# Selective scan: a re-ordered front, B rows spread in pairs, and the second half's step sizes and rows made inside the loop

**Profile.** The page is one execution under the profiler, slowest core; times in us unless marked ns, Lnnn a source line. Parts: engine busy times, 40 slices in busy tenths (PEclk is TensorE's granted clock), DMA queues, the critical chain, the costliest instruction groups (busy, mean ns, idle before and its releaser), DMA issues. The chain is left out here.

```text
span 1771.6 us, 16496 instructions
## 1 busy us (share of the span) xinstructions
PE 1544.0 (87%) x5247; PEld 844.3 (48%) x5258; DVE 1222.8 (69%) x1999; ACT 870.5 (49%) x1581; POOL 350.7 (20%) x224
## 2 busy tenths in 40 slices
PE   5997788788889999997999999766878887899998
PEld 2565355367644434443455555323323332457776
DVE  7586567343436627668888988577689999756665
ACT  5554245344322303337888888445655543324443
POOL 1000431331001101100000000000049967213331
PEclk8998999986779999999999999875979999999999
DMA  2002764260030000022111121101000000111110
GB/s 81 1 1 83 250 225 168 75 119 1 1 144 0 0 1 14 1 73 71 31 41 58 51 48 41 66 20 68 10 0 1 1 0 0 41 30 51 51 51 24
DMA packets 45852, 88.22 MB, mean 50 GB/s; under 512 B 10082, under 2 KB 27445, under 8 KB 43463
## 3 DMA queue, kind: packets, MB, share of 16 engines
q1 hardware_dynamic: 40678, 61.48, 11.9%
q0 software_dynamic: 5088, 25.69, 4.2%
HBM read 70.49 MB, written 7.22 MB: 44 GB/s over the span
## 5 line engine op out<-in xcount | busy, mean ns | idle before, releaser
L2920 POOL TENSOR_TENSOR s_bu<-s_rep,s_du 128x1024 f32<-128x1024 f32 x64 | 150.6, 2353 | 586.5 <-ACT s_rep L2819 537.2
L2761 DVE TENSOR_TENSOR_SCAN s_bu<-bank,s_bu 128x1024 f32<-128x1024 f32 x64 | 146.0, 2281 | 10.3 <-ACT bank L2828 9.7
L159 PE MATMUL bank<-e_xs,e_wsp 128*128 128x512 f32 x528 | 127.7, 391 | 0.7 <-issue 0.7
L3011 PE MATMUL bank<-s_bu,ident 128*128 128x512 f32 x256 | 125.4, 613 | 0.7 <-DVE s_dl L2719 0.2
L2828 ACT ACTIVATE bank<-s_dl,s_an 128x510 f32<-128x510 f32 x128 | 83.0, 683 | 72.2 <-DVE s_bu L2761 72.2
L159 PEld LDWEIGHTS bank<-e_xs,e_wsp 128*128 128x128 f32 x528 | 99.0, 188 | 22.8 <-issue 1.9
L159 PE MATMUL bank<-r_am,r_b 128*128 128x512 f32 x240 | 106.0, 593 | 1.4 <-DVE r_am L1716 1.4
L159 PE MATMUL bank<-conditioned,g_wqk 128*128 128x512 f32 x160 | 79.3, 621 | 4.1 <-ACT g_th L2216 3.8
L1774 ACT ACTIVATE r_sl<-bank 128x512 f32<-128x512 f32 x28 | 16.7, 597 | 133.1 <-PE bank L159 133.0
L1788 POOL TENSOR_TENSOR r_ys<-r_y,r_y 128x512 f32<-128x512 f32 x14 | 21.0, 1501 | 307.6 <-DVE r_y L1728 307.6
L3118 DVE TENSOR_TENSOR e_s<-e_s,bank 128x512 f32<-128x512 f32 (+1 forms) x50 | 34.3, 687 | 68.8 <-ACT e_s L3250 68.7
(11 more groups left out here) (506 smaller groups left out, 3583.3 us busy)
## 6 DMA issues: line engine op xcount, KB each, us to landing
g_turn<-g_q SPq DMA_DIRECT2D x64, 128.0 KB, 2.3
e_wgu<-in_e_gu SPq DMA_DIRECT2D x22, 256.0 KB, 2.6
b_vw<-b_values SPq DMA_DIRECT2D x48, 64.0 KB, 3.2
e_wd<-in_e_down SPq DMA_DIRECT2D x22, 128.0 KB, 2.5
r_w<-in_r_w SPq DMA_DIRECT2D x3, 896.0 KB, 8.2
g_wqk<-in_g_qk SPq DMA_DIRECT2D x4, 640.0 KB, 3.9
g_wgv<-in_g_gv SPq DMA_DIRECT2D x4, 640.0 KB, 4.6
g_wo<-in_g_wo SPq DMA_DIRECT2D x4, 512.0 KB, 3.5
```

Source lines behind the costliest of these rows:

```text
L159: last = e.matmul(out, lhs, rhs, start=start and n == 0, stop=stop and n == len(pairs) - 1, skip_group_check=True)
L2761: e.tensor_tensor_scan(b, flat(k.pairs[n % 2][:, :, :]), b, 0.0, ALU.mult, ALU.add).then_inc(k["s_scanned"].up(), 1)
L2920: e.tensor_tensor(m.bu[n % m.NBU][:, :, :], m.rep[:, 2 * np:2 * np + 2, :], m.du[:, et, half(h)].unsqueeze(1).to_broadcast([P, 2, HALF]), ...
L3011: summed = e.matmul(banks[6][:, :], k.ident[:, :], m.bu[(n - 1) % m.NBU][:, i, :], start=np == 0 and i == 0, stop=np == m.NP - 1 and i == ...
```

**Timings so far.**

| what | value |
| --- | --- |
| time, median of 3 runs | 1771.95 us (1767.76 to 1772.95) |
| time of the profiled execution | 1772.82 us |
| span of the profiled execution | 1771.6 us |
| busy over the span: PE, DVE, ACT, POOL | 87%, 69%, 49%, 20% |
| 1284 to 1300 us of the span: busy DVE, granted TensorE clock | 12.92 of 16.00 us, 0.56 |
| 1300 to 1320 us: busy DVE, granted TensorE clock | 15.16 of 20.00 us, 0.75 |
| 1360 to 1400 us: busy DVE, POOL, granted TensorE clock | 39.79 and 40.00 of 40.00 us, 1.00 |

**Reference program.**

```python
xn = x * jax.lax.rsqrt(jnp.mean(x * x, axis=-1, keepdims=True) + EPS) * norm_w
skip = xn @ W_skip.T
u = xn @ W_in.T
uc = jax.lax.conv_general_dilated(u.transpose(0, 2, 1), conv_w, (1,), [(DC - 1, 0)], dimension_numbers=('NCH', 'OIH', 'NCH'), feature_group_count=E)
u = jax.nn.silu(uc.transpose(0, 2, 1) + conv_b)
delta = jax.nn.softplus(u @ Wd1.T @ Wd2.T + bd2)
Bt = u @ WB.T
Ct = u @ WC.T
A = -jnp.exp(A_log)

def step(h, inps):
    d_l, b_l, c_l, u_l = inps
    h = jnp.exp(d_l[..., None] * A) * h + (d_l * u_l)[..., None] * b_l[:, None, :]
    y_l = jnp.einsum('ben,bn->be', h, c_l)
    return (h, y_l)
...
y = (y + u * W_D) * jax.nn.silu(skip)
return y @ W_out.T
```

**Patch.** The front is put in another order on TensorE and ScalarE: silu of the first half stands between the taps of the second, and the first small projection ahead of the last input projection. The first eight rows of B are spread two at a time into banks 6 and 7 and copied out by one instruction. Three of the four products `s_du` of the first half are made ahead of the loop. For the second half, `raw`, the positive part, the softplus and the splitting of the rows into three parts leave VectorE and the beginning of the loop: ScalarE (`positive`, copies) and GpSimd (subtractions) do them between jobs 8 and 32. The skip projections and gates are put later in the loop. An unused set of tiles (`s_up`) is dropped.

```diff
-    SKIP = [4, 6, 8, 10, 17, 19, 21, 23]
-    OUT = [6, 9, 11, 13, 20, 22, 24, 26]
-    GATE = [8, 11, 22, 24, 26, 28, 30, 32]
+    SKIP = [5, 7, 16, 19, 33, 35, 49, 52]
+    OUT = [7, 10, 19, 22, 35, 38, 52, 55]
+    GATE = [8, 12, 21, 25, 37, 40, 54, 57]
+    RAW, ABS = [10, 12, 13, 14], [12, 14, 15, 16]
+    STEP = [23, 24, 27, 28, 29, 30, 31, 32]
...
+    for h in range(NH):
+        for et in range(ET):
+            selective_conv(k, e, h, et)
     for et in range(ET):
-        selective_conv(k, e, 0, et)
-    for et in range(ET):
-        selective_conv(k, e, 1, et)
-    for et in range(ET):
-        selective_positive(k, e, 0, et)
-    selective_rows(k, e, 0)
+        selective_positive(k, e, et)
+    selective_rows(k, e)
...
+    for et in range(1, 3):
+        e.wait_ge(*k["s_delta"].at(et + 1))
+        e.tensor_tensor(m.du[:, et, half(0)], m.dl[:, et, half(0)], m.u[:, et, half(0)], ALU.mult).then_inc(k["s_du"].up(), 1)
...
         if n == 0:
-            for et in range(2):
-                selective_positive(k, e, 1, et)
-            selective_rows(k, e, 1)
-        if n == 1:
-            for et in range(2, ET):
-                selective_positive(k, e, 1, et)
-        if 2 <= n < 5:
-            et = n - 1
-            e.wait_ge(*k["s_delta"].at(et + 1))
-            e.tensor_tensor(m.du[:, et, half(0)], m.dl[:, et, half(0)], m.u[:, et, half(0)], ALU.mult).then_inc(k["s_du"].up(), 1)
+            e.wait_ge(*k["s_delta"].at(4))
+            e.tensor_tensor(m.du[:, 3, half(0)], m.dl[:, 3, half(0)], m.u[:, 3, half(0)], ALU.mult).then_inc(k["s_du"].up(), 1)
...
-        if n in (42, 46):
-            selective_add(k, e, 0, (n - 42) // 4)
+        if n in (44, 48):
+            selective_add(k, e, 0, (n - 44) // 4)
...
+    def tap(h, et):
+        e.wait_ge(*k["s_in"].at(4 * h + et + 1))
+        e.activation(m.u[:, et, half(h)], banks[4 * h + et][:, :], ACT.Identity, scale=k.vcol("s_conv", et * 4 + 3),
+                     bias=k.vcol("s_conv_b", et)).then_inc(k["s_in_out"].up(), 1)
...
+    def positive(et):
+        e.activation(m.dl[:, et, half(1)], banks[7][:, :], ACT.Relu, bias=k.vcol("s_bd2", et)).then_inc(k["s_late_positive"].up(), 1)
...
+    def pair_out(p):
+        e.wait_ge(*k["s_spread_b"].at(2 * p + 2))
+        e.copy(m.rep[:, 2 * p:2 * p + 2, :], k.pairs[3][:, :, :]).then_inc(k["s_rep"].up(2), 2)
...
-    for h in range(NH):
-        for et in range(ET):
-            e.wait_ge(*k["s_in"].at(4 * h + et + 1))
-            e.activation(m.u[:, et, half(h)], banks[4 * h + et][:, :], ACT.Identity, scale=k.vcol("s_conv", et * 4 + 3),
-                         bias=k.vcol("s_conv_b", et)).then_inc(k["s_in_out"].up(), 1)
     for et in range(ET):
-        silu(0, et)
+        tap(0, et)
+    silu(0, 0)
+    silu(0, 1)
+    tap(1, 0)
+    tap(1, 1)
+    silu(0, 2)
+    tap(1, 2)
+    silu(0, 3)
     low_out(0)
+    tap(1, 3)
+    silu(1, 0)
+    silu(1, 1)
+    absolute(0, 0)
+    absolute(0, 1)
+    silu(1, 2)
+    absolute(0, 2)
+    absolute(0, 3)
+    silu(1, 3)
     for et in range(ET):
-        absolute(0, et)
-    for et in range(ET):
-        silu(1, et)
+        softplus_exp(0, et)
     e.wait_ge(*k["load_s"].at(96))
     e.activation(m.an[:, :, :], m.an[:, :, :], ACT.Exp).then_inc(k["s_rates"].up(), 1)
-    for et in range(ET):
-        softplus_exp(0, et)
...
     softplus_log(0)
     low_out(1)
-    spread_out(0)
-    spread_out(1)
+    pair_out(0)
     e.wait_ge(*k["s_rates_ready"].at(1))
     decays(0)
-    absolute(1, 0)
-    absolute(1, 1)
+    pair_out(1)
     decays(1)
...
-    for et in range(ET):
-        e.activation(m.diag[:, et, :], k.ident[:, :], ACT.Copy, scale=k.vcol("s_wd", et)).then_inc(k["s_diag"].up(), 1)
-    for r in range(4, 8):
-        spread_out(r)
+    e.wait_ge(*k["s_bc"].at(2))
+    e.copy(m.rest[1][:, :], banks[4][0:2 * N, :]).then_inc(k["s_late_rows"].up(), 1)
+    pair_out(2)
     for n in range(len(m.JOBS)):
         if n >= 2:
             decays(n)
-        if 5 <= n < 9:
-            softplus_exp(1, n - 5)
-        if n == 10:
+        if n == 2:
+            pair_out(3)
+            for et in range(ET):
+                e.activation(m.diag[:, et, :], k.ident[:, :], ACT.Copy, scale=k.vcol("s_wd", et)).then_inc(k["s_diag"].up(), 1)
+        if 3 <= n < 7:
+            spread_out(2 * n + 2)
+            spread_out(2 * n + 3)
+        if n == 8:
+            e.wait_ge(*k["s_late_rows"].at(1))
+            e.copy(m.bc3[0:2 * N, half(1)], m.rest[1][:, :]).then_inc(k["s_late_high"].up(), 1)
+        if n == 17:
+            e.wait_ge(*k["s_late_rest"].at(1))
+            e.copy(m.middle[1][:, :], m.rest[1][:, :]).then_inc(k["s_late_middle"].up(), 1)
+            e.copy(m.bc3[2 * N:4 * N, half(1)], m.rest[1][:, :]).then_inc(k["s_late_middle"].up(), 1)
+        if n == 22:
+            e.wait_ge(*k["s_late_rest"].at(2))
+            e.copy(m.bc3[4 * N:6 * N, half(1)], m.rest[1][:, :]).then_inc(k["s_rows_late"].up(), 1)
+        if n in m.ABS:
+            absolute(1, m.ABS.index(n))
+            positive(m.ABS.index(n))
+        if n in (16, 17):
+            softplus_exp(1, 2 * (n - 16))
+            softplus_exp(1, 2 * (n - 16) + 1)
+        if n == 18:
             softplus_log(1)
-        if 1 <= n < 5:
-            spread_out(2 * n + 6)
-            spread_out(2 * n + 7)
         if n in m.OUT:
...
     for n, (h, et, np) in enumerate(m.JOBS):
-        if 14 <= n < 22:
-            x, o = (n - 14) // 2, m.dl[:, (n - 14) // 2, half(1)]
-            if n % 2 == 0:
+        if n == 13:
+            e.wait_ge(*k["s_late_high"].at(1))
+            e.tensor_tensor(m.rest[1][:, :], m.rest[1][:, :], m.bc3[0:2 * N, half(1)], ALU.subtract).then_inc(k["s_late_rest"].up(), 1)
+        if n == 19:
+            e.wait_ge(*k["s_late_middle"].at(2))
+            e.tensor_tensor(m.rest[1][:, :], m.rest[1][:, :], m.middle[1][:, :], ALU.subtract).then_inc(k["s_late_rest"].up(), 1)
+        if n in m.STEP:
+            x, o = m.STEP.index(n) // 2, m.dl[:, m.STEP.index(n) // 2, half(1)]
+            if m.STEP.index(n) % 2 == 0:
                 e.wait_ge(*k["s_log"].at(4 if x else 3))
-                e.wait_ge(*k["s_positive"].at(4 + x + 1))
+                e.wait_ge(*k["s_late_positive"].at(x + 1))
                 e.tensor_tensor(o, o, m.sp[:, x, half(1)], ALU.add).then_inc(k["s_delta"].up(), 1)
             else:
...
     def spread_b(r):
         if r >= 16:
-            e.wait_ge(*k["s_skip_out"].at(8))
-            e.wait_ge(*k["s_rows_ready"].at(2))
-        if r:
-            e.wait_ge(*k["s_rep"].at(r))
+            e.wait_ge(*k["s_skip_out"].at(4))
+            e.wait_ge(*k["s_rows_late"].at(1))
+        e.wait_ge(*k["s_rep"].at(r))
         x = r % 16
         mm(e, banks[7][:, :], [(m.pick3[:, x:x + 1].to_broadcast([6 * N, P]), m.bc3[:, half(r // 16)])]).then_inc(k["s_spread_b"].up(), 1)
+
+    def spread_pair(p):
+        if p:
+            e.wait_ge(*k["s_rep"].at(2 * p))
+        for i in range(2):
+            x = 2 * p + i
+            last = e.matmul(banks[6 + i][:, :], m.pick3[:, x:x + 1].to_broadcast([6 * N, P]), m.bc3[:, half(0)], start=True, stop=True, skip_group_check=True)
+        last.then_inc(k["s_spread_b"].up(2), 2)
...
     def low(h):
-        e.wait_ge(*k["s_u"].at(4 * h + 4))
-        mm(e, banks[5 if h else 0][:, :], [(m.wd1[:, x, :], m.u[:, x, half(h)]) for x in range(ET)]).then_inc(k["s_low"].up(), 1)
+        if h:
+            e.wait_ge(*k["s_conv"].at(18))
+        for x in range(ET):
+            e.wait_ge(*k["s_u"].at(4 * h + x + 1))
+            last = e.matmul(banks[5 if h else 0][:, :], m.wd1[:, x, :], m.u[:, x, half(h)], start=x == 0, stop=x == ET - 1, skip_group_check=True)
+        last.then_inc(k["s_low"].up(), 1)
 
     def rows(h):
-        if h == 0:
-            e.wait_ge(*k["s_conv"].at(15))
-        mm(e, banks[4 + 2 * h][0:2 * N, :], [(m.wbc[:, x, :], m.u[:, x, half(h)]) for x in range(ET)]).then_inc(k["s_bc"].up(), 1)
+        mm(e, banks[4][0:2 * N, :], [(m.wbc[:, x, :], m.u[:, x, half(h)]) for x in range(ET)]).then_inc(k["s_bc"].up(), 1)
...
     for h in range(NH):
         e.wait_ge(*k["normed"].at(6 + h + 1))
-        for et in range(ET):
-            mm(e, banks[4 * h + et][:, :], [(m.win[:, c, tile(et)], k.XC[:, c, half(h)]) for c in range(CT)]).then_inc(k["s_in"].up(), 1)
+        for et in range(ET - h):
+            inner(h, et)
     e.wait_ge(*k["load_s"].at(96))
-    e.wait_ge(*k["s_in_out"].at(8))
     low(0)
+    inner(1, ET - 1)
+    e.wait_ge(*k["s_low_out"].at(1))
     for et in range(ET):
         raw(0, et)
+    e.wait_ge(*k["s_conv"].at(15))
     rows(0)
     low(1)
+    e.wait_ge(*k["s_rows_ready"].at(1))
+    e.wait_ge(*k["s_conv"].at(24))
+    spread_pair(0)
     rows(1)
-    e.wait_ge(*k["s_rows_ready"].at(1))
-    spread_b(0)
-    spread_b(1)
-    raw(1, 0)
-    raw(1, 1)
-    spread_b(2)
-    spread_b(3)
-    raw(1, 2)
-    raw(1, 3)
-    for r in range(4, 8):
-        spread_b(r)
+    spread_pair(1)
```

(116 more changed lines are left out.)

**Effect.** Run time went down by 0.77%.

The changed kernel takes 1758.66 us (median of 4 runs, 1756.34 to 1758.86), the kernel before 1769.95 us on the same chip; the ratio is 0.9923, with a 95% interval of 0.99 to 0.9946. By the ratio that is 13.6 us less (1 - 0.9923, times 1769.95), and by the interval 9.6 to 17.7 us; the two medians alone differ by 11.3 us. The profiled execution has a span of 1757.6 us, 14.0 us less than before.

What follows compares the result with a forecast made beforehand. The prediction took the selective scan to be bound by a serial front, then by VectorE. Savings of 8 us (front) and 11 us (start of the loop), less 3 us, gave 16 us, about 1756 us, range 1745 to 1767.

Steps and rivals of the forecast that it cites:

- 8 us of front: Before the first scan: the first small projection is copied out near 1255.5 to 1256.5, not 1264.16; about 8 us saved.
- I count 11 of the 17 us: First to sixth scan: 34.4 us where five jobs need 17.5; 11 us saved, limited by TensorE's clock and copies of B.
- I take 3 us off: In the loop: ScalarE and GpSimd get second-half work, some decays come late; 3 us of the gain lost.
- The rival of the prediction: 58 jobs: ScalarE, waiting for late projections, holds back decays; 3.49 to 3.90 us each, 24 us, about 1777; slower given 0.06.

**Why the prediction was right in sum and wrong in two terms.**

The forecast was 1756 us, 16 us less, from 8 us of front, 11 us at the start of the loop and 3 us given back in the loop; measured were 1758.66 us and 13.6 us (interval 9.6 to 17.7). Direction and sum held, and so did the two sources of the gain; two terms were off by about 6 us each and cancelled, so that the sum came out so close is luck.

The main cause of the gain is the start of the loop. Between the first and the sixth scan the changed kernel needs 17.6 us where the kernel before needed 34.4, so 16.8 us went. The larger part, 10.3 us, is work that VectorE no longer does there, and the rest is waiting. These are some of its lines in the kernel before, between the first and the sixth scan:

```profile
1286.15 1.39 DVE L2711 TENSOR_SCALAR s_dl<-bank,vecs 128x512 f32<-128x512 f32 x2
...
1288.87 1.93 DVE L2699 CAST s_middle<-s_rest 32x512 bf16<-32x512 f32 x1
...
1300.84 2.29 DVE L2761 TENSOR_TENSOR_SCAN s_bu<-bank,s_bu 128x1024 f32<-128x1024 f32 x1 [0.96 <-ACT bank L2828]
...
1305.97 2.29 DVE L2761 TENSOR_TENSOR_SCAN s_bu<-bank,s_bu 128x1024 f32<-128x1024 f32 x1 [1.13 <-ACT bank L2828]
1308.18 2.23 DVE L2772 TENSOR_TENSOR s_du<-s_dl,s_u 128x512 f32<-128x512 f32 x1
```

There the ten instructions for the second half's positive parts and rows took 7.4 us, the two products `s_du` that now stand ahead of the first scan 2.9 us, and VectorE was idle for 7.7 us (2.78 us ahead of the first multiplication, 4.96 us ahead of three scans), against 1.25 us in the changed kernel; together these are the 16.8 us. With ten instructions of the same sizes put back on VectorE, for which nobody waited, the five jobs took 29.2 us again, 11.6 more, and with a wait of TensorE on them 27.7 us, 10.0 more; some 2 us of either is idle time that comes with them, and in the first the instructions were slower than the original ones (9.7 us). Spreading rows of B in pairs is worth 3.9 us more, nearly all of it waiting: with single rows the five jobs took 21.6 us. If the two add up, 1 to 3 us are left over; the two products moved ahead of the loop are as large, but were not put back.

The front was forecast right. With its new order alone the kernel took 0.9951 of the time before (interval 0.9935 to 0.9968), and the first scan came 7.3 us sooner after the first convolution; in the changed kernel 8.6 us sooner, against 8 forecast.

The step that failed first: "I count 11 of the 17 us", because TensorE's clock might stay low and the copies of B would pace GpSimd. All of the 17 us came. The granted clock was low again, but for a shorter time; the windows of the changed kernel behind scan 0 (columns: stretch and its length in us, busy us of PE, PEld, DVE, ACT and POOL with counts, granted TensorE clock, DMA share, GB/s):

```profile
1276.00:1290.00 14.00, 9.96 (x22) 3.07 (x20) 12.76 (x8) 9.58 (x18) 9.39 (x4) 0.63 0.00 1
1290.00:1310.00 20.00, 15.64 (x44) 6.38 (x42) 16.82 (x10) 11.27 (x20) 13.99 (x7) 1.00 0.00 0
```

Before, the first 16 us of the loop had 0.56 and the next 20 us 0.75. The copies of B hardly paced the loop any more: VectorE idled for TensorE 0.87 us ahead of one multiplication and for GpSimd 0.38 us ahead of one scan in these jobs, no more. The term was too small by 5.8 us.

The step that failed second: "I take 3 us off" for the work moved to ScalarE and GpSimd. The 58 jobs behind the sixth scan cost 9.2 us more (211.7 against 202.5 us). Decays and inputs that come late because engines work in their own order were forecast; the size, and the instructions behind which they stand, were not. The prediction named the second half's positive parts, row copies and subtractions; the runs showed gates, skip products and table loads. Two places were shown by taking them away. With two skip evictions and two gates put later the 58 jobs took 205.2 us: GpSimd no longer stood at a gate ahead of the input of job 8, nor ScalarE at a skip product ahead of the decays of job 36. With the second half's logarithm left out they took 206.9 us: its two table loads no longer stood between two pairs of decays. Alone, the two are worth 6.5 and 4.8 us; both at once were not tried. Together that is more than the 9.2 us lost, and the kernel before paid for its own two table loads too (a wait of 1.16 us at the twelfth scan), so not all of it is loss by the change. The rival of the prediction, ScalarE's in-order waits lengthening each job from 3.49 to 3.90 us and the total to about 1777 us, was so partly true: 3.65 us each.

Both table loads last 1.28 us, and the next activation starts right behind them. The Trainium skill, "ScalarE: Activation LUTs", section "What ACT_TABLE_LOAD costs", gives about 1283 ns for the load, with which the trace agrees, and about 1380 ns of drain on top for every switch, which it doesn't show here: exponentials end at 1342.64, the load starts at 1342.66, and the logarithm at 1343.95.

Behind the loop the profiled execution of the changed kernel took 1.66 us more than that of the kernel before, which was not foreseen and isn't shown to come from the change. With the new order of the front alone, and the loop as before, the rest of the program took 252.4 us too; of the eight profiled executions, the kernel before and the one without the logarithm took 250.7 to 250.8 us there, the six others 252.4 to 252.5. The granted clock differs with it: from 10 to 20 and from 20 to 30 us behind the end of the last scan it was 0.83 and 1.00 in the first two, 0.73 and 0.93 in the changed kernel, and this with the new front alone:

```profile
1522.91:1532.91 10.00, 8.74 (x38) 6.56 (x37) 5.96 (x9) 6.01 (x7) 0.95 (x1) 0.69 0.56 177
1532.91:1542.91 10.00, 10.00 (x24) 4.40 (x23) 8.65 (x25) 4.37 (x8) 2.16 (x2) 0.97 0.00 0
```

What sets this stays open.

**What to carry to other kernels.**

This loop, bound by one engine, was entered faster once that engine did little but the loop's own work from the first job on; look for what only later jobs need, and try it on other engines, and later. But an instruction moved into another engine's stream also moves the place where that engine waits in order: for every moved wait, look up what stands behind it in the same stream and how much lead it has. Here the loss was at single jobs (three scans with 2.3 to 3.1 us of waiting), so a table of the times from scan to scan shows it, where an average over the loop doesn't.

**What the runs showed of the hardware that was not expected.**

Some of VectorE's instructions between SBUF tiles took three to six times as long when GpSimd had begun an instruction just before. In the changed kernel, ahead of scan 0:

```profile
1272.20 2.58 POOL L2951 TENSOR_TENSOR s_bu<-s_rep,s_du 128x1024 f32<-128x1024 f32 x1 [517.86 <-ACT s_rep L2819]
1272.49 3.43 DVE L2755 TENSOR_TENSOR s_du<-s_dl,s_u 128x512 f32<-128x512 f32 x2
```

Two products that take 0.69 us each when GpSimd is idle took 3.43 us, 2.1 more than their own time: the first took 2.83 us and lasted until GpSimd's instruction was over, the second 0.68. They stand ahead of the first scan, which starts as they end, at 1275.85, though its decays ended at 1274.64 and its input at 1274.78. The Trainium skill, "SBUF — State Buffer", section "Who interferes with whom", says that a VectorE instruction with two SBUF inputs contends with a GpSimd instruction that reads SBUF, and, of VectorE's two-port modes, that whoever issues first gets the shared pair of ports for the whole instruction. The trace agrees with the first, and the 2.83 us fit the second for an instruction with two SBUF inputs as well. The scan and the multiplication, which have one input in PSUM, keep their 2.28 and 1.19 us beside GpSimd. Also, a 32x512 cast from SBUF to SBUF took 0.41 us in one run, with GpSimd idle, and 2.55 us in another, beside one of GpSimd's inputs.
